# Key bias of the cross-attention: from products on VectorE to rows on TensorE

## What was changed

The key bias is made on TensorE. VectorE's eight keyX instructions go. In their place the weight wq.T bk is split once into a high and a low column (keyS, one small copy on ScalarE and one small subtraction on VectorE), TensorE multiplies the two columns with XH and XL of each half (8 matmuls of 400 moving columns for each half, 2 output rows), ScalarE copies the two rows out with the constant added (crow), and TensorE turns them into columns, against a vector of ones. Around it, `combine_cross_bias` comes after `to_features(1, 0)` instead of before it and has one more product, and VectorE takes up the last group of U_VO before the copy of gv instead of after the third XL.

```diff
@@ tensor
             def combine_cross_bias():
-                pe.wait_ge(tok_ready, 8 + HB)
...
+                at = HALF + 2 * KC
+                pe.matmul(ps[0:2, 7, at:at + 1], qks[:, :], ones1[:, :], start=True, stop=True).then_inc(gv_made, 1)
...
+            def key_bias_rows(h):
+                pe.wait_ge(key_low, 1)
+                pe.wait_ge(x_ready, 16)
+                for k in range(KC):
+                    pe.matmul(ps[0:2, 6 + h, 0:HALF], keyS[:, k, :], half(XH, h, k), start=(k == 0), stop=False)
+                    mm = pe.matmul(ps[0:2, 6 + h, 0:HALF], keyS[:, k, :], half(XL, h, k), start=False,
+                                   stop=(k == KC - 1))
+                mm.then_inc(c_row, 1)
...
             def key_bias_columns():
-                pe.wait_ge(x_ready, 16)
+                pe.wait_ge(c_row_sb, 2)
                 for b in range(B):
-                    if b % HB == 0:
-                        pe.wait_ge(key_ready, b // HB + 1)
-                    mm = pe.matmul(ps[0:T, 6, b:b + 1], keyX[b // HB][:, b % HB * T:(b % HB + 1) * T], ones1[:, :],
+                    mm = pe.matmul(ps[0:T, 6, b:b + 1], crow[:, b * T:(b + 1) * T], ones2[:, :],
                                    start=True, stop=True)
...
             unit(U_VO, 1, [0, 1, 2])
+            to_features(1, 0, tiles[0])
             combine_cross_bias()
-            to_features(1, 0, tiles[0])
             unit(U_VO, 1, [3])
...
             unit(U_A, 0)
+            key_bias_rows(0)
             unit(U_A, 1, [0])
+            key_bias_rows(1)
             cross_scores(0)
             unit(U_A, 1, [1])
             key_bias_columns()
@@ scalar
+            def key_bias_rows(h):
+                act.wait_ge(c_row, h + 1)
+                act.activation(crow[:, h * HALF:(h + 1) * HALF], ps[0:2, 6 + h, 0:HALF], ACT.Identity,
+                               bias=qk2[:, :]).then_inc(c_row_sb, 1)
...
             norm_features(1, 0)
+            act.wait_ge(gv_ready, 1)
+            act.activation(keyS[:, :, 0], gv[:, KC:2 * KC], ACT.Copy).then_inc(key_high, 1)
...
             unit(U_A, 1, [0])
+            key_bias_rows(0)
+            key_bias_rows(1)
             split_ct(1, 0)
@@ vector
                     dve.wait_ge(x_high, 8 * i + KC * h + k + 1)
-                    if i == 1:
-                        key_product(h, k)
...
-            def key_product(h, k):
-                key = gv[:, KC + k:KC + k + 1]
-                if k == 0:
-                    if h == 0:
-                        dve.wait_ge(gv_ready, 1)
-                    dve.tensor_scalar(keyX[h][:, :], half(XT, h, 0), key, qks[:, 0:1], ALU.mult,
-                                      ALU.add).then_inc(key_step, 1)
-                    return
-                dve.wait_ge(key_step, (KC - 1) * h + k)
-                dve.scalar_tensor_tensor(out=keyX[h][:, :], in0=half(XT, h, k), scalar=key, in1=keyX[h][:, :],
-                                         op0=ALU.mult, op1=ALU.add
-                                         ).then_inc(key_step if k < KC - 1 else key_ready, 1)
...
             unit(U_VO, 1, [1, 2])
+            affine_features(1, 0, [1])
+            norm_features(1, 0, [0, 1])
+            unit(U_VO, 1, [3])
+
             dve.wait_ge(gv_made, 1)
             dve.tensor_copy(gv[:, :], ps[:, 7, HALF:HALF + 2 * KC]).then_inc(gv_ready, 1)
-            affine_features(1, 0, [1])
-            norm_features(1, 0, [0, 1])
+            dve.tensor_copy(qk2[:, :], ps[0:2, 7, HALF + 2 * KC:HALF + 2 * KC + 1]).then_inc(gv_ready, 1)
             affine_features(1, 0, [3])
-            norm_features(1, 0, [2])
-            unit(U_VO, 1, [3])
-            norm_features(1, 0, [3])
+            norm_features(1, 0, [2, 3])
+            dve.wait_ge(key_high, 1)
+            dve.tensor_tensor(keyS[:, :, 1], gv[:, KC:2 * KC], raw(keyS[:, :, 0]), ALU.subtract).then_inc(key_low, 1)
```

More of the change, by code:

```diff
@@ L157, in build @@
         utok = sb("utok", "R2", 2 * HS + 7872, [T, 2, D])
-        keyX = [sb("keyX0", "R2", 4 * HS, [P, HALF]), sb("keyX1", "R2", 2 * HS + 7872, [P, HALF])]
+        crow = sb("crow", "R3", CTS, [2, N])
         sprob = [sb("sprob%d" % h, "R5", 1600 * h, [T, HB, T]) for h in range(2)]
@@ L190, in build @@
         u_k = sb("u_k", "R2", 27648, [P, D])
+        keyS = small("keyS", [P, KC, 2], F32R)
         gv = small("gv", [P, 2 * KC])
         qk = small("qk", [P, KC])
-        qks = small("qks", [P, 1])
+        qks = small("qks", [P, 2])
+        qk2 = small("qk2", [2, 1])
         ones1 = small("ones1", [P, 1])
@@ L196, in build @@
         vob = small("vob", [P, KC])
+        ones2 = small("ones2", [2, 1])
         fold = small("fold", [2 * NE, NE])
@@ L263, in build @@
         gv_made, gv_ready = sem("gv_made"), sem("gv_ready")
-        key_step, key_ready = sem("key_step"), sem("key_ready")
-        c_col, c_col_sb = sem("c_col"), sem("c_col_sb")
+        key_high, key_low = sem("key_high"), sem("key_low")
+        c_row, c_row_sb, c_col, c_col_sb = sem("c_row"), sem("c_row_sb"), sem("c_col"), sem("c_col_sb")
         c_scores, c_max, c_exp, c_rec = sem("c_scores"), sem("c_max"), sem("c_exp"), sem("c_rec")
@@ L446, in _ @@
             pool.memset(nhalf[:, :], -0.5)
+            pool.memset(ones2[:, :], 1.0)
             pool.memset(ones1[:, :], 1.0)
+            pool.memset(qks[:, 1:2], 0.0)
             pool.wait_ge(pool_step, 2)
@@ L561, in to_features @@
                 for k in range(KC):
-                    if (i, h, k) == (1, 0, KC - 1):
-                        pe.wait_ge(gv_ready, 1)
                     for j in range(HB):
@@ L649, in combine_cross_bias @@
                         at = HALF + KC * i + e
-                        mm = pe.matmul(ps[:, 7, at:at + 1], u[:, e * P:(e + 1) * P], ones1[:, :], start=True,
-                                       stop=True)
-                mm.then_inc(gv_made, 1)
+                        pe.matmul(ps[:, 7, at:at + 1], u[:, e * P:(e + 1) * P], ones1[:, :], start=True, stop=True)
+                at = HALF + 2 * KC
+                pe.matmul(ps[0:2, 7, at:at + 1], qks[:, :], ones1[:, :], start=True, stop=True).then_inc(gv_made, 1)
             def self_prob_transpose(h):
@@ L1031, in _ @@
             norm_features(1, 1)
-            act.wait_ge(gv_ready, 1)
             unit(U_A, 0)
+            act.wait_ge(gv_ready, 2)
             unit(U_A, 1, [0])
+            key_bias_rows(0)
+            key_bias_rows(1)
             split_ct(1, 0)
```

## The computation

```python
x = _ln(tgt + sa, g1, be1)
q1 = x @ wq.T + bq
k2 = memory @ wk.T + bk
cscores = jnp.einsum('btd,bmd->btm', q1, k2) / jnp.sqrt(jnp.float32(DKQ))
ca = jnp.einsum('btm,bmd->btd', jax.nn.softmax(cscores, axis=-1), v2)
```

## Baseline

| what | value |
|---|---|
| time, median of 3 runs | 546.72 us (544.02 to 551.73) |
| the profiled execution's own time | 551.73 us |
| its span in the trace | 549.9 us |
| TensorE matmul busy | 528.9 us (96%) |
| VectorE busy | 330.2 us (60%) |
| ScalarE busy | 222.2 us (40%) |
| GpSimd busy | 100.7 us (18%) |
| mean granted TensorE clock | 0.982 |
| chain that ended last, share of TensorE, VectorE, DMA, ScalarE | 70%, 13%, 9%, 4% |

### Its profile

How to read it: one execution, slowest core, us unless ns; L and a number is a source line. 1 busy time by engine, 2 the same in 40 slices (tenths; PEclk the granted TensorE clock), 3 DMA queues, 4 the chain that set the end, 5 groups by cost and what they waited for, 6 DMA issues and landing times.

```text
span 549.9 us, 7542 instructions
## 1 busy us (share of the span) xinstructions
PE 528.9 (96%) x3014; PEld 503.7 (92%) x3014; DVE 330.2 (60%) x557; ACT 222.2 (40%) x388; POOL 100.7 (18%) x91
## 2 busy tenths in 40 slices
PE   7899999999999999987999999998999999999996
PEld 6789999899987879987999999997999999999995
DVE  3753789795688977967364334268494355432225
ACT  2653542384678874353435063304414322220200
POOL 1410430121031315045600000005430000000000
PEclk9999999899999999998799999999999999999999
DMA  8681212031599950820122221102220024010003
GB/s 232 175 313 56 60 73 76 1 109 54 199 330 297 302 190 3 211 98 16 64 77 76 77 76 33 46 0 78 76 77 1 0 77 154 9 69 0 1 1 119
DMA packets 18405, 53.75 MB, mean 98 GB/s; under 512 B 1602, under 2 KB 2402, under 8 KB 15810
## 3 DMA queue, kind: packets, MB, share of 16 engines
q1 hardware_dynamic: 18370, 53.27, 29.8%
HBM read 51.63 MB, written 1.64 MB: 97 GB/s over the span
## 4 chain that ended last, share of the span: by engine, by line
PE 70%; DVE 13%; DMA 9%; ACT 4%; issue 2%; POOL 1%; SPq 1%; DVEq 0%; ACTq 0%
PE ps L550 19%; PE ps L552 19%; PE ps L551 19%; DMA ctR<-ctxt_in 4%; DMA WR<-wts_in 3%; PE ps L587 2%; DVE XL L1218 2%; DMA tok<-x_in 2%; DMA cnR<-ctxn_in 1%; PE ps L565 1%; DVE ctL L1111 1%; DVE bnst L1180 1%; PE ps L598 1%; DVE sprob L1246 1%; PE ps L724 1%
## 5 line engine op out<-in xcount | busy, mean ns | idle before, releaser
L550 PE MATMUL ps<-XH,WH 128*128 128x400 f32 x352 | 123.9, 352 | 4.8 <-DVE XL L1218 3.7
L552 PE MATMUL ps<-XH,WL 128*128 128x400 f32 x352 | 122.6, 348 | 0.0
L551 PE MATMUL ps<-XL,WH 128*128 128x400 f32 x352 | 122.5, 348 | 0.0
L550 PE MATMUL ps<-AH,WH 128*128 128x400 f32 x288 | 101.4, 352 | 4.3 <-DVE AL L1132 4.1
L551 PE MATMUL ps<-AL,WH 128*128 128x400 f32 x288 | 100.2, 348 | 0.0
L552 PE MATMUL ps<-AH,WL 128*128 128x400 f32 x288 | 100.2, 348 | 0.0
L550 PEld LDWEIGHTS ps<-XH,WH 128*128 128x128 f32 x352 | 67.1, 191 | 7.7 <-DVE XL L1218 4.7
L466 POOL TENSOR_TENSOR WL<-WR,WH 128x512 fp32r<-128x512 f32 x38 | 53.0, 1425 | 79.7 <-ACT WH L868 79.7
L551 PEld LDWEIGHTS ps<-XL,WH 128*128 128x128 f32 x352 | 67.0, 190 | 0.0
L552 PEld LDWEIGHTS ps<-XH,WL 128*128 128x128 f32 x352 | 67.1, 191 | 0.0
L550 PEld LDWEIGHTS ps<-AH,WH 128*128 128x128 f32 x288 | 54.8, 190 | 6.3 <-DVE AL L1132 6.0
(11 more groups left out here) (178 smaller groups left out, 842.8 us busy)
## 6 DMA issues: line engine op xcount, KB each, us to landing
WR<-wts_in SPq DMA_DIRECT2D x20, 1024.0 KB, 4.8
ctR<-ctxt_in SPq DMA_DIRECT2D x16, 722.0 KB, 5.7
cnR<-ctxn_in SPq DMA_DIRECT2D x16, 512.0 KB, 6.3
cnR<-ctxn_in SPq DMA_DIRECT2D x8, 256.0 KB
tok<-x_in SPq DMA_DIRECT2D x1, 1600.0 KB
tok<-x_in SPq DMA_DIRECT2D x4, 384.0 KB, 10.4
cnR<-ctxn_in SPq DMA_DIRECT2D x8, 160.0 KB
VR<-wvo_in SPq DMA_DIRECT2D x4, 256.0 KB, 6.4
```

The costliest lines, as they stand in the source:

```text
L550: pe.matmul(dst, wh, half(mh, h, k), start=(k == 0), stop=False)
L551: pe.matmul(dst, wh, half(ml, h, k), start=False, stop=False)
L552: mm = pe.matmul(dst, wl, half(mh, h, k), start=False, stop=(k == KC - 1))
```

## Expected

The prediction took TensorE's issue to bound the kernel between about 94 and 135 us. 2.9 + 0.2 - 0.6 = +2.5 us, on a median of 546.72, gave 549.2 us, range 545.0 to 552.5.

## Measured

The kernel now needs 0.92% more time.

| | before | after |
|---|---|---|
| median of 22 runs | 543.7 us (538.48 to 551.73) | 546.98 us (544.67 to 551.88) |
| ratio, 95% interval | | 1.0092 (1.0068 to 1.0116) |
| the profiled execution's own time, span | 551.73 us, 549.9 us | 545.29 us, 543.5 us |
| its mean granted clock | 0.982 | 0.996 |

The kernel became slower, by 3.3 us between the medians and by 5.0 us by the ratio (0.0092 of 543.7). Over all 22 runs of each the means are 544.30 and 547.51 us, 3.2 us apart. The two spans in the table must not be subtracted.

What follows compares the result with a forecast made beforehand.

Steps and rivals of the forecast that it cites:

- Bound by TensorE's issue, although VectorE is busy for 10.94 of 11 us: From 94 to 135 us TensorE's issue sets the time; from 114 to 125 us TensorE is busy for 10.44 us too.
- Two output rows do not shorten a matmul, 2.9 us for 16: The 16 new matmuls of 400 moving columns cost 0.18 us each despite two output rows, 2.9 us in all.
- Only 0.6 us of the freed time is on the path: Of some 5 us freed on VectorE, only TensorE's wait for evacuation AL, about 0.6 us, comes back.
- The new order may add a few tenths: VectorE's new order may cost a few tenths of a us where the third and fourth chunk come later.
- The small extra product adds 0.2 us: The extra small product on TensorE costs perhaps 0.2 us, by estimate.
- Turning rows into columns costs the same: Turning the rows into columns replaces sums of the same count, so it adds nothing.
- The clock drop at 96 us stays: From 96 to 100 us the granted clock of 0.59, costing some 1.6 us, remains after small products and transposes swap.
- The rival way to a large loss: Clock drops behind the thin matmuls; late context loads cost cross-attention waits near 6.65 us each; slower by over 2%: 0.02.
- The delay is passed on to the end: From the scores through the row maximum to the context load at 157.01 us, loads start later by TensorE's whole delay.

## Afterwards

### Why the prediction was nearly right, and which terms were off

Two marks are used below: the first small product or transpose behind the third group of U_VO (at about 93 us), and the first matmul of the context scores (at about 127 us). "At full clock" means, of a kernel's time, the mean over its runs of the span times the granted clock, and of a stretch between the marks, that the granted clock was 1.00 there.

**The main cause.** The change moved work from VectorE, which was off the path for all but short stalls, to TensorE, whose list of instructions is the path: 16 matmuls of 400 moving columns, 0.18 us apart, 2.93 us in the trace. With only 4 of the 16 the two marks lie 2.18 us closer (32.37 for 34.55 us), which is 12 times 0.18, and the kernel took 537.9 us at full clock against 540.8 to 541.0 for the changed kernel and 538.3 for the one before. At full clock the changed kernel is 2.4 us slower on one chip with the kernel before (error 0.4; over all runs on that chip 2.0, error 0.5).

**"Bound by TensorE's issue, although VectorE is busy for 10.94 of 11 us": right but for the stalls below.** From 114 to 125 us VectorE looked full. With the change VectorE's share of that stretch fell by 3.1 us and TensorE gained 0.4. With the keyX products left out and nothing in their place the kernel gained 1.5 us (error 0.6), of more than 5 us of VectorE work.

**"Two output rows do not shorten a matmul, 2.9 us for 16": right.** The timeline has 1.47 + 1.46 us.

**"Only 0.6 us of the freed time is on the path": the term that was too small.** The stall before the second half of U_A was 0.6 to 0.7 us (from 33.22 to 32.55 us between the two marks without keyX, half clock). But the trace that was read had TensorE at half clock from about 97 to 100 us, which gave VectorE time to catch up. In another execution of the same kernel, with full clock there, TensorE waited a further 0.9 us for XS, the evacuation that the product of two weights behind it needs, held up by the keyX products of the first half. From the first matmul of that product to the token transposes it took 3.92 us (97.70 to 101.62); with the rows on TensorE, the small products and VectorE's list in the order of before and the clock full there too, it took 2.78 (98.19 to 100.97) and nothing was waited for. So the change gives back 0.7 us in some executions and 0.7 + 1.1 = 1.8 in others: between the marks it costs 36.12 - 33.22 = 2.9 us with the dip and 34.55 - 32.83 = 1.7 us without. The first of these stalls isn't VectorE's load alone: its last keyX product took 1.67 us where the others of its kind took 0.63, and the XL behind it 1.67 where others took 0.57, both while GpSimd made WL (from 120.65 us on). That GpSimd lengthened them was not tried by a run.

**"The new order may add a few tenths": right.** With the old order put back, the same marks lie 0.45 us (35.67 for 36.12) and 0.39 us (34.16 for 34.55) closer, and the kernel is 0.4 us faster at full clock (540.3 for 540.8, error 0.4). TensorE waits there for XL in the new order and for nothing in the old one.

**"The small extra product adds 0.2 us": right in size.** At full clock the small products and transposes take 3.34 us instead of 3.16 (92.75 to 96.09 and 92.28 to 95.44 us, up to the next matmul of U_VO).

**"Turning rows into columns costs the same": a little too low.** The 16 sums stand between two groups of U_A, behind the second mark. The last matmul in front of them and the first one behind start 1.53 us apart in the kernel before (133.00 and 134.53 us) and 1.78 in the changed one (134.66 and 136.44); the second trace of each has 1.53 and 1.77. That is 0.24 us more.

**The terms together.** With the dip: 2.93 for the rows, 0.2 for the small product, 0.45 for the order and 0.24 for the columns, less 0.7, are 3.1 us. Without it: 2.93 + 0.2 + 0.39 + 0.24 - 1.8 = 2.0 us. The measured 2.4 lies between. The forecast of 2.5 had its main term right and came this near by luck in the rest: the stall that it took too low is about made up for by the order and the columns, which its sum left out.

**"The clock drop at 96 us stays": not so simple.** It comes and goes with the execution, with the small products ahead of the transposes as well as behind them. The rival way to a large loss, drops behind the new thin matmuls, did not happen: the granted clock is 1.00 from 114 to 125 us, and none of the eight traces has a new drop between 101 and 200 us.

**"The delay is passed on to the end": right on average only.** In the context stage TensorE's waits vary between executions. These are its waits for the exponentials in the second trace of the kernel before (from 90 to 240 us) and in the changed kernel's (from 100 to 270 us):

```profile
PE ps L711 <- ACT prob L959: 3.0, 2, 2.3
```

```profile
PE ps L721 <- ACT prob L976: 1.1, 2, 0.7
```

One pair of traces could thus show the whole delay swallowed there. The means over 12 and 20 runs do not: 2.4 us stay at the end. Whether a few tenths are swallowed regularly was not tried.

Further on the traces differ in one more place. VectorE makes three XL one behind the other while GpSimd begins its WL; these are the rows of the kernel before and of the changed kernel:

```profile
253.24 4.85 DVE L1218 TENSOR_TENSOR XL<-XT,XH 128x400 fp32r<-128x400 f32 x3
253.19 6.03 POOL L466 TENSOR_TENSOR WL<-WR,WH 128x512 fp32r<-128x512 f32 x4 [9.73 <-ACT WH L868]
```

```profile
253.06 2.65 DVE L1237 TENSOR_TENSOR XL<-XT,XH 128x400 fp32r<-128x400 f32 x3
253.56 6.45 POOL L471 TENSOR_TENSOR WL<-WR,WH 128x512 fp32r<-128x512 f32 x4 [8.65 <-ACT WH L880]
```

Where GpSimd starts with the first XL, the three take 4.85 us; where it starts 0.5 us later, 2.65. TensorE then waits for XL for 2.3 us in one trace and 2.1 in the other of the kernel before, and the granted clock from 260 to 265 us is 0.56 and 0.66; in the six other traces, the one without keyX among them, it waits 1.0 us there and the clock stays at 1.00. Both traces of before are of executions near the top of its range (551.73 and 548.73 us), so whether its usual executions do this too, and whether the change has a part in it, stays open.

**The sum and the time.** +2.5 us was forecast; 2.4 us at full clock, 3.2 us between the means of all 22 runs of each, 3.3 us between the medians and 5.0 us by the ratio were measured. The forecast time of 549.2 us lay 2.2 us over the median of 546.98, mainly because it started from 546.72, the median of three runs of before, where 22 runs have 543.7.

**What is open.** The ratio of 1.0092 holds more than the 2.4 us. Some 1.8 of its 5.0 us come from which runs it is taken over, since the means of all 22 runs of each kernel are 3.2 us apart. Clock may be another part: on one chip 1.3 of 3.7 us were clock (0.9932 against 0.9955), but another group of runs of before had 0.9930, and the old order had 0.9950 once and 0.9927 once. So no run shows that the change itself lowers the clock, nor rules out some tenths. For 21 of the 22 runs of before in the result no clock is at hand, so their 3.2 us can't be divided into path and clock.

The Trainium skill, page "TensorE: Matmul & The Clock Gate", section "What's actually happening", says that the monitor behind the clock runs freely and isn't reset when a kernel starts, so that the place of a change of clock varies. The traces fit this without showing it: two executions of the changed kernel have 0.58 and 1.00 from 96 to 100 us, and no run tells why.

### What to carry to other kernels

Before moving work off an engine that looks full, look at how long the engine on the path really waited for it, and price the new work on the path by its moving columns: a matmul with two output rows costs what one with 128 does. Read that wait in more than one execution, since a clock dip in front of it can hide it. When two versions differ by half a per cent, set the clock off (span times granted clock) before believing a ratio, and take the means over all runs as well: one kernel gave 1.0006 and 1.0076 here, and 1.8 and 2.0 us at full clock, and the means over all 22 runs of each kernel are 3.2 us apart where the ratio has 5.0.

### What the runs showed of the hardware that was not expected

- The granted clock falls to half at about 96 us, behind some 3.3 us of small products and transposes, in some executions and not in others of the same program: 0.58 and 1.00 over the same 4 us. The next matmuls of 400 columns then start 0.33 us apart, not 0.18, and the stretch costs about 1.56 us (7.19 against 5.63 us from the first transpose to the first matmul of combine_cross, 92.53 to 99.72 and 92.75 to 98.38 us).
- A slower TensorE can hide a stall: from the first small product to the token transposes the kernel before took 9.73 us with the dip (93.75 to 103.48) and 9.34 without (92.28 to 101.62), a gain of 0.4 where 1.56 us of clock came back.
- Weights of 128x2 load in 0.08 us (82 to 87 ns) where 128x128 take 0.19, and this does not bring the matmuls any closer: 0.18 us from start to start either way.
- Some of VectorE's instructions are longer while GpSimd is at work, and others are not. XL (two inputs from SBUF) took 0.57 us alone and 1.63 to 1.67 while GpSimd made WL, the keyX product 0.63 and 1.67; acc<-ps,cst,XH, which reads one of its inputs from PSUM, took 0.62 to 0.63 both at 252.08 us, before GpSimd began, and at 258.01, in the middle of it.
